# Setup statistics, weight pieces and late layernorm sums reordered in a fused attention, FFN and expert kernel

### Which function is being tuned?

```python
# x: (2, 2048, 512), ctx: (2, 128, 512)
x = x + xattn(layernorm(x), ctx)                 # relu projections, relu scores + mask, no softmax
x = x + quantised_ffn(layernorm(x), weight, bias)  # both operands on an FP6 grid, blocks of 32 with a scale
x = x + mix(layernorm(x), ctx, W, b)             # x @ W1.T + mean(ctx) @ W2.T + b
x = x + experts(layernorm(x), Wg, bg, w1, b1, w2, b2, w3, b3)
# experts: logits, softmax over the tokens, top 128 tokens for each of 16 experts,
# three matmul layers on those, times the probability, added into the rows of x

def _layernorm(x, axis=-1, eps=1e-05):
    m = jnp.mean(x, axis=axis, keepdims=True)
    v = jnp.var(x, axis=axis, keepdims=True)
    return (x - m) / jnp.sqrt(v + eps)
```

### What was edited?

Setup: the statistics of tiles 6 and 7 go ahead of the low part of tile 4 on VectorE. The quantised FFN weight is made and dequantised in four pieces, two of them before the low part of tile 5, and on GpSimd two dequantised pieces and the low part of query chunk 2 stand before the rstds of tiles 8 and 9. Turns: for tiles 24 to 29 (`THIRD`) the third layernorm's sums are made by two ScalarE passes in the turn after that of the residual, in place of `bn_stats` and `bn_aggr`. In turn 31 the fourth rstd of tile 27 stands behind `xd` on GpSimd (before, it ended turn 30), its normalisation behind the high part of `xd` on ScalarE, the logit scaling behind the residual on VectorE, and the logit transpose inside the mix matmuls on TensorE.

```diff
+    THIRD = range(N - 8, N - 2)
+    def stats3_done(eng, j):
+        if j in THIRD:
+            eng.wait_ge(sm.a_st3, j - THIRD.start + 1)
+        elif j < THIRD.start:
+            eng.wait_ge(sm.d_st3, j + 1)
+        else:
+            eng.wait_ge(sm.d_st3, j + 1 - len(THIRD))
+    def fourth_later(j):
+        return j == N - 5
+    def rows_later(k):
+        return logits_of(k) is not None and fourth_later(k - 4)
...
 # TensorE
-        def mix(j):
+        def mix(j, rows=None):
...
             low_tokens(0)
+            if rows is not None:
+                logit_rows(rows)
...
-            if logits_of(k) is not None:
+            if logits_of(k) is not None and not rows_later(k):
                 logit_rows(logits_of(k))
             if valid(k - 2) and k - 2 != N - 1:
-                mix(k - 2)
+                mix(k - 2, logits_of(k) if rows_later(k) else None)
...
 # ScalarE
+        def sums3(j):
+            m = mv[2][:, j % slots[2], :]
+            n = j - THIRD.start
+            act.wait_ge(sm.d_x2, j + 1)
+            act.wait_ge(sm.a_st3, n)
+            act.activation(squares3[:, :], x2[j % 2][:, :], ACT.Copy, scale=-1.0 / D, accum_out=m[:, 0:1])\
+                .then_inc(sm.a_sum3, 1)
+            act.wait_ge(sm.a_sum3, n + 1)
+            act.activation(squares3[:, :], x2[j % 2][:, :], ACT.Square, bias=m[:, 0:1], accum_out=m[:, 1:2])\
+                .then_inc(sm.a_st3, 1)
...
         for k in range(LAST + 1):
+            late = scores_of(k - 1) is not None
+            if k - 2 in THIRD and late:
+                sums3(k - 2)
             j = k
             if valid(j):
                 ...  (xc of tile k)
+            if k - 2 in THIRD and not late:
+                sums3(k - 2)
...
-            if drain(k) and SUMMED.start <= k - 4 < N - 1:
+            if drain(k) and SUMMED.start <= k - 4 < N - 1 and not fourth_later(k - 4):
                 norm4(k - 4)
...
                 hi(sm.a_hi2, xd_h[:, :, :], in4(ps_tb))
+            if fourth_later(k - 4):
+                norm4(k - 4)
...
 # VectorE
         setup("wf scales")
-        lo1(4)
         stats1(6)
         stats1(7)
+        lo1(4)
+        setup("wf8_0")
+        setup("wf8_1")
         lo1(5)
         stats1(8)
         stats1(9)
         lo1(6)
-        setup("wf8")
+        setup("wf8_2")
+        setup("wf8_3")
         lo1(7)
...
-            if logits_of(k) is not None:
+            if logits_of(k) is not None and not rows_later(k):
                 logit_scale(logits_of(k))
...
                 dve.tensor_tensor(x2[j % 2][:, :], ps_f[:, :], x1_of(j)[:, :], ALU.add).then_inc(sm.d_x2, 1)
-                dve.wait_ge(sm.d_x2, j + 1)
-                stats(2, j, x2[j % 2], sm.d_st3)
+                if rows_later(k):
+                    logit_scale(logits_of(k))
+                if j not in THIRD:
+                    dve.wait_ge(sm.d_x2, j + 1)
+                    stats(2, j, x2[j % 2], sm.d_st3)
...
 # GpSimd
+        dequantise_rows(0)
+        dequantise_rows(1)
+        q_lo(*q_of(2))
         rstd1_pair(8)
-        q_lo(*q_of(2))
         q_lo(*q_of(3))
-        pool.wait_ge(sm.d_set, V["wf8"])
-        w = stage[3][:, :, :].rearrange("p c (n k) -> p (c n) k", k=QBLK)
-        pool.tensor_tensor(w, wf8[:, :].rearrange("p (n k) -> p n k", k=QBLK), spread(wstat[1][:, :], C * NB),
-                           ALU.mult).then_inc(sm.g_set, 1)
+        dequantise_rows(2)
+        dequantise_rows(3)
         def mix_bias(j):
             pool.wait_ge(sm.p_t3, j + 1)
-            pool.wait_ge(sm.d_st3, j + 1)
+            stats3_done(pool, j)
...
                 (xd of tile k)
+            if fourth_later(k - 4):
+                rstd_of(3, k - 4, sm.d_st4, sm.g_r4)
...
-                if valid(k - 3):
+                if valid(k - 3) and not fourth_later(k - 3):
                     rstd_of(3, k - 3, sm.d_st4, sm.g_r4)
```

More of the change, by code:

```diff
@@ L70, in build @@
         d_x1 d_st1 d_st2 d_st3 d_st4 d_lo1 d_lo2 d_lo3 d_lg d_x2 d_x3 d_xs d_q8 d_amax d_s d_shi
-        p_ch a_sum a_st4 a_xn1 a_xc a_xn4 a_hi1 a_hi2 a_hi3 a_q a_s a_l a_seg
+        p_ch a_sum a_st4 a_sum3 a_st3 a_xn1 a_xc a_xn4 a_hi1 a_hi2 a_hi3 a_q a_s a_l a_seg
         g_r1 g_r2 g_r3 g_r4 g_b4 g_x1b g_xd g_qlo g_x2b s_lo
@@ L171, in build @@
     squares = place("squares", [P, D], at=at_cd + 12 * 1024)
+    squares3 = place("squares3", [P, D], at=at_cd + 14 * 1024)
     lg_wide = place("lg_wide", [P, GRP, P], at=at_cd + 10 * 1024)
@@ L362, in build @@
     A = counts("wq0 wq1 k0 k1 k2 k3 wsum v0 wf0 wf1 wf2 wf3 wcn v1 wc0 wc1 gt wc2 wc3 crow row0 row1")
-    V = counts("wgc wq0 wq1 wf8 va0 v0 wf0 wf1 wf2 wf3 va1 mean wc0 wc1 v1 w1g wc2 wc3 cbcol cg")
+    V = counts("wgc wq0 wq1 wf8_0 wf8_1 wf8_2 wf8_3 va0 v0 wf0 wf1 wf2 wf3 va1 mean wc0 wc1 v1 w1g wc2 wc3 cbcol cg")
     T = counts("wgm k0 k1 k2 k3 v0 wf0 wf1 wf2 wf3 v1 wc0 wc1 gt w1g wc2 wc3 crow col row0 cg row1")
-    GS = counts("half mean k01 k23 wf")
+    GS = counts("half mean k01 k23 wf_0 wf_1 wf_2 wf")
     order = [(0, 0), (0, 1)]
@@ L1415, in setup @@
                 then(dve.tensor_scalar(sc, sc, FP6_TO_FP8, None, ALU.mult))
[L1416 to L1421, removed]
+            if what in ("wf8_0", "wf8_1", "wf8_2", "wf8_3"):
+                c = int(what[4])
+                part = slice(c * NB, (c + 1) * NB)
+                dve.tensor_tensor(wf8[:, c * D:(c + 1) * D].rearrange("p (n k) -> p n k", k=QBLK),
+                                  w[:, part, :], spread(rec[:, part], NB), ALU.mult, saturate=False)\
+                    .then_inc(sm.d_set, 1)
             if what in ("wf0", "wf1", "wf2", "wf3"):
@@ L1901, in rstd_of @@
                 stats4_done(pool, j)
+            elif which == 2:
+                stats3_done(pool, j)
             else:
                 pool.wait_ge(d_sem, j + 1)
-            summed = which == 3 and j in SUMMED
+            summed = (which == 3 and j in SUMMED) or (which == 2 and j in THIRD)
             if summed:
@@ L1964, in _, with dequantise_rows @@
         q_lo(*q_of(1))
+        def dequantise_rows(c):
+            pool.wait_ge(sm.d_set, V[f"wf8_{c}"])
+            blk = slice(c * NB, (c + 1) * NB)
+            pool.tensor_tensor(stage[3][:, c, :].rearrange("p (n k) -> p n k", k=QBLK),
+                               wf8[:, c * D:(c + 1) * D].rearrange("p (n k) -> p n k", k=QBLK),
+                               spread(wstat[1][:, blk], NB), ALU.mult).then_inc(sm.g_set, 1)
+        dequantise_rows(0)
+        dequantise_rows(1)
+        q_lo(*q_of(2))
         rstd1_pair(8)
-        q_lo(*q_of(2))
         q_lo(*q_of(3))
-        pool.wait_ge(sm.d_set, V["wf8"])
-        w = stage[3][:, :, :].rearrange("p c (n k) -> p (c n) k", k=QBLK)
-        pool.tensor_tensor(w, wf8[:, :].rearrange("p (n k) -> p n k", k=QBLK), spread(wstat[1][:, :], C * NB),
-                           ALU.mult).then_inc(sm.g_set, 1)
+        dequantise_rows(2)
+        dequantise_rows(3)
         def mix_bias(j):
             pool.wait_ge(sm.p_t3, j + 1)
-            pool.wait_ge(sm.d_st3, j + 1)
+            stats3_done(pool, j)
             if j == 0:
```

### Where does the old version spend its time?

The page is one execution under the profiler, slowest core; times in us unless marked ns, Lnnn a source line. Parts: engine busy times, 40 slices in busy tenths (PEclk is TensorE's granted clock), DMA queues, the critical chain, the costliest instruction groups (busy, mean ns, idle before and its releaser), DMA issues.

```text
span 757.7 us, 12471 instructions
## 1 busy us (share of the span) xinstructions
PE 706.5 (93%) x4420; PEld 624.2 (82%) x4420; DVE 566.9 (75%) x1006; ACT 388.7 (51%) x592; POOL 431.1 (57%) x599
## 2 busy tenths in 40 slices
PE   6999999999999999999998059999999999999995
PEld 5765888888888888888887047999999999999994
DVE  5786789888888988886897994666666666666661
ACT  5755445454444545344553303656666666666641
POOL 2635788888888888777784704144443333333222
PEclk9999999999999999999999559999999999999998
DMA  9610121221222221110123715388888888887744
GB/s 313 249 29 14 42 84 66 90 72 56 99 71 73 83 78 65 56 58 29 58 85 118 259 55 154 117 240 243 239 233 235 236 243 232 237 244 234 200 85 56
DMA packets 53902, 102.89 MB, mean 136 GB/s; under 512 B 5392, under 2 KB 6480, under 8 KB 53840
## 3 DMA queue, kind: packets, MB, share of 16 engines
q1 hardware_dynamic: 46672, 85.31, 34.1%
q0 software_dynamic: 7168, 16.78, 10.0%
HBM read 76.68 MB, written 25.17 MB: 134 GB/s over the span
## 4 chain that ended last, share of the span: by engine, by line
PE 46%; DMA 20%; issue 17%; DVE 10%; POOL 4%; ACT 2%; POOLq 0%; DVEq 0%; ACTq 0%
PE bank L260 23%; DMA out<-y,ids 19%; PE bank L267 5%; PE banks L619 4%; PE banks L625 3%; PE banks L260 2%; PE banks L629 2%; PE banks L630 2%; DVE pack L1690 1%; DVE left L1700 1%; DVE pos L1692 1%; DVE bn L1350 1%; POOL xd L1994 1%; POOL x L2000 0%; DMA tok<-xn,ids 0%
## 5 line engine op out<-in xcount | busy, mean ns | idle before, releaser
L2055 POOL DMA_INDIRECT out<-y,ids x32 | 76.2, 2380 | 171.1 <-DVE y L1859 166.2
L1362 DVE TENSOR_TENSOR w_l<-w_raw,w_h 128x2048 fp32r<-128x2048 f32 x45 | 103.0, 2289 | 31.5 <-ACT w_h L1054 31.5
L1313 ACT ACTIVATE h<-bank,b 128x512 f32<-128x512 f32 x64 | 44.0, 688 | 106.1 <-PE bank L260 102.9
L1362 DVE TENSOR_TENSOR hT_l<-h,hT_h 128x512 fp32r<-128x512 f32 x64 | 44.2, 691 | 65.4 <-ACT hT_h L1319 65.4
L1054 ACT ACTIVATE w_h<-w_raw 128x2048 fp32r<-128x2048 f32 x48 | 90.6, 1925 | 2.3 <-DMA w_raw<-w 2.3
L1350 DVE BATCH_NORM_STATS2 bn<-x 128x6 f32<-128x512 f32 x119 | 81.9, 688 | 8.2 <-DMA x<-x 5.1
L260 PE MATMUL bank<-tokT_h,w_h 128*128 128x256 f32 x252 | 71.3, 283 | 0.0
L260 PE MATMUL bank<-tokT_l,w_h 128*128 128x256 f32 x252 | 71.3, 283 | 0.0
L260 PE MATMUL bank<-tokT_h,w_l 128*128 128x256 f32 x252 | 71.3, 283 | 0.0
L260 PE MATMUL bank<-hT_h,w_l 128*128 128x256 f32 x240 | 67.9, 283 | 0.0
L260 PE MATMUL bank<-hT_l,w_h 128*128 128x256 f32 x240 | 67.9, 283 | 0.0
(11 more groups left out here) (316 smaller groups left out, 2243.4 us busy)
## 6 DMA issues: line engine op xcount, KB each, us to landing
w_raw<-w SPq DMA_DIRECT2D x48, 1024.0 KB, 6.8
x<-x SPq DMA_DIRECT2D x32, 256.0 KB, 2.7
out<-x SPq DMA_DIRECT2D x32, 256.0 KB, 2.1
xn<-xn SPq DMA_DIRECT2D x32, 256.0 KB, 2.0
mask<-mask_t SPq DMA_DIRECT2D x8, 256.0 KB, 3.1
stage<-wk SPq DMA_DIRECT2D x1, 1024.0 KB, 8.2
stage<-wq SPq DMA_DIRECT2D x2, 512.0 KB, 8.0
stage<-wf SPq DMA_DIRECT2D x1, 1024.0 KB, 10.3
```

The costliest lines, as they stand in the source:

```text
L1313: act.activation(h32[n % 2][:, :], ps_hid[n % 4][:, :], ACT.Relu, bias=bias)
L1362: dve.tensor_tensor(dst, src, hi_part, ALU.subtract).then_inc(sem, 1)
L2055: pool.indirect_dma_start(out=out_rows, out_offset=bass.IndirectOffsetOnAxis(ap=ids[:, r:r + 1], axis=0), in_=y[e % 2][b][:, :], in_offset ...
```

### How fast was the old version?

| | |
|---|---|
| median of three runs | 759.83 us (759.07 to 759.87) |
| profiled execution | 759.54 us, span 757.7 us, granted TensorE clock 0.972 |
| busy: TensorE | 706.5 us (93%) |
| busy: VectorE | 566.9 us (75%) |
| busy: ScalarE | 388.7 us (51%) |
| busy: GpSimd | 431.1 us (57%) |
| `bn_stats`, all layernorms | 119 x 688 ns, 81.9 us |

### What did the forecast say?

TensorE was taken to bound most of the first phase, with serial top-k and experts keeping the gain. 759.8 less 0.9 (setup) and 1.6 (drain), plus 0.5 (ScalarE), gave 757.8 us, range 756.6 to 759.4.

### What happened to the run time?

About level: a run takes 0.36% less time than it did.

The changed kernel takes 756.46 us (median of 7, 756.02 to 757.18) against 759.76 us before (median of 7, 758.82 to 759.87). The ratio is 0.9964, interval 0.9954 to 0.9974; by the ratio that is 2.7 us, by the medians 3.3 us. The profiled execution has a span of 754.2 us, before 757.7 us.

What follows compares the result with a forecast made beforehand.

Steps and rivals of the forecast that it cites:

- the terms of the last turns: Drain: VectorE relieved of statistics and logit scaling in the turns of the last tiles, about 1.6 us gained in all.
- The setup, forecast 0.9 us: Setup: statistics moved into VectorE idle time end TensorE's 0.58 us wait; dequantisation apart from low part of v, 0.3 us more.
- The turns of tiles 28 and 29, forecast 0.5 us: Drain: statistics off VectorE for the first two of tiles 27 to 29, GpSimd packed as tightly, 0.5 us gained together.
- 0.8 us for the statistics: Drain, last of three tiles: third-layernorm statistic, 0.83 us of VectorE work, taken off; 0.8 us gained.
- 0.3 us for the logit scaling: Drain: logit scaling, 0.6 us to the next start, goes behind the residual; work only moved, so 0.3 us gained.
- GpSimd's delayed rstd keeps it from becoming the next limit: Drain: moving the rstd later on GpSimd stops GpSimd from becoming the next limit; no size of its own.
- ScalarE, price forecast at 0.5 us: Two added ScalarE passes per tile, at least 1.4 us, use idle time but high parts queue behind; 0.5 us lost.
- the forecast's way to a slower kernel: Sums on ScalarE delay high parts of x2 and xd by up to 0.6 us in six turns, giving 761.0 us.

### Why was the prediction nearly right, and where its sum was not?

**The outcome.** The change makes the kernel 2.7 us faster (ratio 0.9964, interval 0.9954 to 0.9974, and the same ratio in a repeat): about 1 us in the setup, and 1.6 to 1.8 us in the last turns. The main cause is in turns 30 and 31. `xd` is the dequantised input of the FFN, and each operand has a high part from ScalarE and a low part from VectorE. Before, TensorE was held up three times there: by the low part of `xd` of tile 30 from VectorE, by `xd` of tile 31 from GpSimd, and in front of the mix of tile 29, whose low part VectorE made late. The stretch from the `xd` transposes of tile 30 to the mix of tile 30 took 15.24 us. After, with the third layernorm's statistics off VectorE and the rstd of tile 27 behind `xd` on GpSimd, these three take 0.75, 0.52 and 0.65 us less, and with 0.26 us lost elsewhere the stretch takes 13.58 us. The forecast was 757.8 us with a range of 756.6 to 759.4; the measured medians are 756.46 and 756.70 us, one just below that range and one just inside it. The direction and the two places were right; the terms of the last turns were not, and their errors partly cancelled, which was luck.

**The setup, forecast 0.9 us: right, in both parts.** The claim was that the statistics of tiles 6 and 7 fit into VectorE's idle time, that TensorE's 0.58 us wait at tile 6 goes, and that moving the dequantisation away from the low part of v frees 0.3 us more. With the new setup alone the kernel took 758.57 us against 759.55. In the traces the stretch from tile 5's transposes to the first residual is 0.93 us shorter, tile 6's transposes have no wait, and the low part of v takes 0.76 us instead of 2.16. Of the 0.93 us, 0.65 are there when TensorE reaches the transposes of tile 8 (at 40.27 us before, 39.09 after). The rest, 0.27, comes where VectorE masks the first scores: from ScalarE's reading of them to the first attention product it is 2.64 us instead of 2.91, as the mask no longer waits for the low part of v. Another 0.5 us of the profiles' difference lies before the transposes of tile 5, nearly all of it in the first 12 us, where the order of the work is the same; it isn't counted.

**The turns of tiles 28 and 29, forecast 0.5 us: too much.** The reasoning was that VectorE, without idle time, gives back part of what is taken off it. It gave 0.17 us over the two turns (15.19 to 15.02 us from the `xd` transposes of tile 28 to those of 30). GpSimd had 7.5 us of work a turn without idle time and went on at that pace: the products `xd` came 7.66 and 7.52 us apart before, 7.51 and 7.51 after. TensorE then started its transposes 0.05 us after each product, having waited some 0.1 us for it, too little for the list of waits. The 0.83 us taken off VectorE did not even reach the next operations whole: in the changed kernel the scaling in the quantisation of tile 29 met GpSimd's bias addition and took 1.01 us instead of 0.23. Behind GpSimd stands TensorE: with 1 us of GpSimd work left out of each of these turns, the products came 6.73 and 6.33 us apart, but the transposes on TensorE still 7.39 and 7.32 us. The kernel got no faster (757.14 against 756.70 us): the 0.3 us of these turns were gained, and 0.6 us lost in the stretch behind them, where GpSimd's addition now met the logit parts. VectorE with 7.1 us of work a turn, GpSimd with 7.5 and TensorE with 7.3 to 7.4 were within 0.5 us of one another; relieving one could pay only up to the next.

**The last turn, forecast 0.8 us for the statistics and 0.3 us for the logit scaling: too little, and its condition was right.** The stretch gained 1.66 us. The statistics removed 0.83 us of VectorE work as said, but VectorE gained 1.70 us between the residual of tile 29 and the low part of `xd`: with the statistics gone the logit parts ran ahead of GpSimd's bias addition instead of into it, and the addition that had taken 1.19 us took 0.23. The logit scaling is no term that the runs confirm at 0.3 us: put back together with the other moves of turn 31 it added 0.16 us in front of the mix of tile 29, and the mix was 0.12 us shorter; alone it was not tried. That an operation of VectorE takes about a microsecond or more longer when it meets a long two-input operation of GpSimd shows here, in the low part of v beside the dequantisation (2.16 us instead of 0.76), and where the relieved GpSimd shifted its addition onto another logit operation (1.21 us instead of 0.23). The Trainium skill, GPSIMD Engine Reference, section Specifications, says that GpSimd shares its SBUF interfaces with VectorE and contends with VectorE instructions that have two SBUF inputs; these three have two, and the trace agrees. A residual of VectorE with one input in PSUM took its usual 0.69 us beside such an addition of GpSimd (at 384.83 us after the change).

**"GpSimd's delayed rstd keeps it from becoming the next limit": right.** With the statistics moved but turn 31 as it was (the rstd of tile 27 ahead of `xd`, and the normalisation, the logit scaling and the logit transpose in their old places), `xd` of tile 31 started 1.39 us after its quantised input was ready (389.95 to 391.34). The three rstd operations stood in front, TensorE waited 0.7 us for `xd`, and the kernel took 757.24 us. With turn 31 changed but the statistics on VectorE the kernel took 758.54 us, no better than with neither (758.57). So the statistics carry 1.1 to 1.3 us of the gain, and the four moves of turn 31 0 us alone and 0.5 to 0.8 us behind them; that it is the rstd among the four is read from the trace, not from a run of its own.

**ScalarE, price forecast at 0.5 us: wrong, it cost nothing that shows.** The two passes take 1.57 us per tile, but in turns 30 and 31 the high part that stands behind them still waits 0.52 and 0.51 us for TensorE's transposes, and TensorE's list of waits from 376 to 398 us is empty. Nor did the earlier tiles pay: up to the `xd` transposes of tile 28 the turns take 326.56 us instead of 326.68. So the forecast's way to a slower kernel, high parts delayed by 0.6 us in each of six turns (761.0 us; with the forecast's own terms it adds up to 760.9), did not come either. The row that gave ScalarE's idle time in front of that high part would have told it: 1.99 us before.

The sum had three wrong terms: 0.3 us too much for the turns of tiles 28 and 29, nearly 0.6 too little for the last turn, and 0.5 charged for ScalarE that was not due. The first hid part of the other two. With 0.9 for the setup, 1.8 for the turns and no price for ScalarE it comes to 757.1 us, which is where the ratio puts it.

**What stays open.** The first 26 us differ by 0.2 to 0.6 us between profiles. Both profiles with the old setup reach tile 5 at 26.44 and 26.48 us, those with the new one at 25.89 to 26.21; the second group of small warm-up matmuls on TensorE takes 1.45 to 1.49 us in four of the eight and 0.90 to 1.13 us in the others, but one of the four reaches tile 5 at 25.93 us. Why was not tried.

### What carries over to other kernels?

Where several engines run a pipeline without idle time, add up the work of each per turn before relieving one: the gain ends at the next engine, here after 0.17 us over two turns in which GpSimd and TensorE were nearly as full, and it was whole only in the turn where both slower engines were relieved together. A change that is worth nothing alone can be worth more than half a microsecond behind another, so try such moves as a pair. Where a short VectorE operation shows four times its usual length, look for a long one of GpSimd beside it, as in these traces; where VectorE is on the path, shifting the two apart can be worth more than the short one's own length.

### What did the hardware show that was not expected?

- The same addition of 128x64 elements on VectorE takes 0.22 to 0.23 us, and 1.19 to 1.21 us when it starts beside GpSimd's 128x512 bias addition. It lasts until that ends: 388.95 + 1.19 = 390.14 us, with GpSimd's addition ending at 388.75 + 1.31 = 390.06 us.
- The scaling in the quantisation (128x16, one tensor and one scalar per row in SBUF) is held up too. In the changed kernel it took 1.01 us for tile 29 beside GpSimd's addition, and 0.23 us for tile 28, apart from it.

```profile
371.98 1.30 POOL L2036 TENSOR_TENSOR x<-x,mix_bias 128x512 f32<-128x512 f32 x1
372.30 1.01 DVE L1580 TENSOR_SCALAR xs<-amax,rstd 128x16 f32<-128x16 f32 x1
```

- GpSimd is held up too. Its rstd step for two tiles, 0.22 us for the sum and 0.72 for the power before the change, took 0.55 and 1.01 us after it, beside VectorE's fp8 product of the weight.

```profile
25.36 1.40 DVE L1459 TENSOR_TENSOR ffn_w_fp<-stage,ffn_w_stat 128x512 fp8e4<-128x512 f32 x2
...
25.69 0.55 POOL L1996 TENSOR_SCALAR rstd<-mean_var 128x2 f32<-128x2 f32 x1
26.32 1.01 POOL L1997 TENSOR_TENSOR rstd<-rstd,minus_half 128x2 f32<-128x2 f32 x1
```
